# Reordering TensorE's work at the head of a pipelined transformer loop: state sums and first scores ahead of three turns

### What does this kernel compute?

```python
for l in range(6):
    q, k, v = proj(Wq[l], bq[l]), proj(Wk[l], bk[l]), proj(Wv[l], bv[l])
    Qp, Kp = favor_phi(q, omega[l]), favor_phi(k, omega[l])     # exp features
    # chunks of 128 tokens
    kv_pre = cumsum(Kc^T Vc) - own                              # state of past chunks
    scores = where(tril, Qc Kc^T, 0)
    num = scores Vc + Qc kv_pre
    den = scores.sum(-1) + Qc ks_pre
    a = num / (den + eps)
    h1 = layer_norm(out + a Wo[l] + bo[l])
    out = layer_norm(h1 + relu(h1 W1[l] + bf1[l]) W2[l] + bf2[l])
```

### Which lines change?

On TensorE the sums over past chunks (`attend_state`) and the first half of the scores now stand directly behind `attend_chunks`; the turns of h1, x and the keys follow. The first product's low parts stand behind both of its high parts, and the turn of attention ahead of the product. ScalarE copies the attention sums ahead of h1. Five steps change banks: XD, VP and W2 from 6 to 5, W1b and QP from 5 to 6. (HT stays in 6.) VectorE and GpSimd keep their order.

```diff
-STEADY = [("AVM", 1, (4, 5)), ("HT", 2, (6,)), ("KT", 0, (7,)), ("SC0", 0, (0, 1, 2, 3)), ("XD", 3, (6,)),
-          ("W1b", 2, (5,)), ("T", 1, (4,)), ("W1a", 2, (7,)), ("VP", -1, (6,)), ("SC1", 0, (0, 1, 2, 3)), ("AT", 1, (4,)),
-          ("QP", -1, (5,)), ("KP", -1, (7,)), ("W2", 2, (6,)), ("WO", 1, (4,)), ("LQK", -1, (0, 1, 2, 3)), ("KV", 0, (7,))]
+STEADY = [("AVM", 1, (4, 5)), ("SC0", 0, (0, 1, 2, 3)), ("HT", 2, (6,)), ("XD", 3, (5,)), ("KT", 0, (7,)),
+          ("T", 1, (4,)), ("W1b", 2, (6,)), ("W1a", 2, (7,)), ("VP", -1, (5,)), ("SC1", 0, (0, 1, 2, 3)), ("AT", 1, (4,)),
+          ("QP", -1, (6,)), ("KP", -1, (7,)), ("W2", 2, (5,)), ("WO", 1, (4,)), ("LQK", -1, (0, 1, 2, 3)), ("KV", 0, (7,))]
@@ TensorE
                 def layers(it):
                     if full_task(it - 1):
                         attend_chunks(it - 1)
-                    if full_task(it - 2):
-                        h1_by_feature(it - 2)
-                    if any_task(it):
-                        keys_by_token(it)
-                    if full_task(it - 1):
                         attend_state(it - 1)
                     if full_task(it):
                         scores(it, 0)
+                    if full_task(it - 2):
+                        h1_by_feature(it - 2)
                     if feeds(it - 3):
                         x_by_feature(it - 3)
+                    if any_task(it):
+                        keys_by_token(it)
                     if it == -1:
                         logit_tables()
                         feature_tables()
-                    if full_task(it - 2):
-                        first_product(it - 2, "W1b", (2, 3))
-                        first_product_low(it - 2, "W1b", (2, 3))
                     if full_task(it - 1):
                         attention_by_token(it - 1)
                     if full_task(it - 2):
+                        first_product(it - 2, "W1b", (2, 3))
                         first_product(it - 2, "W1a", (0, 1))
+                        first_product_low(it - 2, "W1b", (2, 3))
                         first_product_low(it - 2, "W1a", (0, 1))
@@ ScalarE
                         last.then_inc(q_read, 1)
+                    if full_task(it - 1):
+                        attn_copy(it - 1)
                     if full_task(it - 2):
                         h1_hi(it - 2)
                         h1_exact(it - 2)
-                    if full_task(it - 1):
-                        attn_copy(it - 1)
                     if any_task(it):
                         keys_by_token(it)
```

### What does the profiler show before the change?

One profiled execution on the slowest core, in us unless ns is written; L12 is line 12 of the kernel. 1 busy time (PEld: TensorE's weight loads), 2 busy tenths in 40 slices (PEclk: granted clock), 3 DMA queues, 4 the chain that ended last, 5 costly groups with the idle time before them and its releaser, 6 DMA issues.

```text
span 340.7 us, 15257 instructions; the slowest of 8 cores (338.0 to 340.7 us)
## 1 busy us (share of the span) xinstructions
PE 319.9 (94%) x6407; PEld 268.0 (79%) x6407; DVE 244.6 (72%) x565; ACT 216.7 (64%) x465; POOL 155.0 (45%) x233
## 2 busy tenths in 40 slices
PE   7878999999999999999999999999999988899993
PEld 7656888788888788887888887888878767578773
DVE  5657678678778678878778877777868476747565
ACT  2545776866876776876776885786675775353340
POOL 3602546624736534744543664562645352045232
PEclk9999999999999999999999999999999999999997
DMA  6102200120100120200011101012500000000000
GB/s 151 71 7 90 66 5 2 33 57 12 66 4 2 35 63 5 64 4 17 19 64 33 35 5 35 2 64 55 131 5 4 1 2 4 2 4 0 1 3 31
DMA packets 4535, 10.67 MB, mean 31 GB/s; under 512 B 652, under 2 KB 2004, under 8 KB 4468
## 3 DMA queue, kind: packets, MB, share of 16 engines
q1 hardware_dynamic: 3936, 9.33, 9.2%
q10 hardware_dynamic: 532, 0.37, 0.4%
HBM read 9.44 MB, written 0.26 MB: 28 GB/s over the span
## 4 chain that ended last, share of the span: by engine, by line
PE 84%; issue 5%; DVE 4%; ACT 3%; POOL 3%; POOLq 0%; DVEq 0%; ACTq 0%
PE banks L667 12%; PE banks L518 11%; PE banks L489 11%; PE banks L604 7%; PE banks L589 7%; PE banks L647 6%; PE banks L597 6%; PE banks L538 4%; PE banks L622 3%; PE banks L654 3%; PE banks L613 3%; PE banks L566 3%; PE banks L554 2%; PE banks L571 1%; PE banks L473 1%
## 5 line engine op out<-in xcount | busy, mean ns | idle before, releaser
L1383 DVE TENSOR_TENSOR scores_masked<-banks,causal 128x1024 f32<-128x1024 f32 x88 | 103.7, 1218 | 23.4 <-PE banks L489 21.5
L1780 POOL TENSOR_TENSOR ln_rstd<-ln_var_eps,minus_half 128x2 f32<-128x2 f32 x22 | 15.5, 706 | 73.9 <-DVE ln_var_eps L1403 73.7
L518 PE MATMUL banks<-scores_masked,v_padded 128*32 128x128 f32 x1408 | 45.4, 274 | 2.6 <-issue 2.2
L489 PE MATMUL banks<-phi_q_by_parity,phi_k 32*64 32x256 f32 (+1 forms) x1408 | 42.2, 334 | 2.5 <-ACT phi_q L1071 1.1
L667 PE MATMUL banks<-w_ffn,ff_feat 128*128 128x128 f32 x352 | 43.8, 276 | 0.4 <-ACT ff_feat L1136 0.4
L1054 ACT ACTIVATE lines_squares<-banks,b_qk 128x256 f32<-128x256 f32 x92 | 36.1, 474 | 9.7 <-PE banks L571 9.7
L667 PEld LDWEIGHTS banks<-w_ffn,ff_feat 128*128 128x128 f32 x352 | 41.3, 192 | 1.3 <-issue 0.6
L518 PEld LDWEIGHTS banks<-scores_masked,v_padded 128*32 128x32 f32 x1408 | 38.3, 110 | 4.2 <-issue 4.2
L1136 ACT ACTIVATE ff_feat<-banks,tables_by_feature 128x256 f32<-128x256 f32 x88 | 36.6, 479 | 4.8 <-PE banks L654 3.3
L489 PEld LDWEIGHTS banks<-phi_q_by_parity,phi_k 32*64 32x64 f32 x1408 | 27.7, 131 | 13.1 <-issue 3.9
L1071 ACT ACTIVATE phi_q<-banks 128x512 f32<-128x512 f32 x22 | 13.2, 598 | 35.2 <-PE banks L589 35.2
(11 more groups left out here) (155 smaller groups left out, 730.4 us busy)
## 6 DMA issues: line engine op xcount, KB each, us to landing
w_ffn<-packed_w_ffn SPq DMA_DIRECT2D x6, 512.0 KB, 4.1
layer_rows<-packed_layer_rows SPq DMA_DIRECT2D x5, 512.0 KB, 3.8
w_attn<-packed_w_attn SPq DMA_DIRECT2D x5, 256.0 KB, 2.5
x_in_tok<-x SPq DMA_DIRECT2D x4, 128.0 KB, 4.9
q_int<-packed_q_int SPq DMA_DIRECT2D x1, 384.0 KB, 5.8
q_bias_rows<-packed_q_bias SPq DMA_DIRECT2D x1, 384.0 KB, 7.0
layer_rows<-packed_layer_rows SPq DMA_DIRECT2D x1, 320.0 KB, 6.3
out<-x_tok SPq DMA_DIRECT2D x2, 128.0 KB, 1.8
```

The costliest lines, as they stand in the source:

```text
L489: return nc.tensor.matmul(P[where, g, CH * at:CH * at + CH * (halves.stop - halves.start)], k, q.rearrange("p h a i -> p (h a i)"), start= ...
L518: ins = nc.tensor.matmul(attn_bank(f)[to:to + 32, CH * s:CH * s + CH], VP[:, buf, s, 8 * f + 2 * g + par, :], SM[:, f, g, 1 - s, :, par, : ...
L1383: nc.vector.tensor_tensor(SM[:, f, 2 * pair:2 * pair + 2].rearrange("p g s h a i -> p g s (h a i)"), by_chunk_, MASK[:, :, :, :, :].rearra ...
```

### How fast was the old version?

| what | value |
|---|---|
| time, median of 3 runs | 341.29 us (341.11 to 342.69) |
| profiled execution | 342.46 us, span of its slowest core 340.7 us |
| TensorE busy | 319.9 us, 94% |
| VectorE busy | 244.6 us, 72% |
| ScalarE busy | 216.7 us, 64% |
| GpSimd busy | 155.0 us, 45% |
| chain that ended last | TensorE 84%, issue 5%, VectorE 4%, ScalarE 3%, GpSimd 3% |

### What was expected?

TensorE was taken to bound the loop; late ScalarE copies would eat the saved switch and add 20 x 0.1 = 2 us, less shorter mask waits, giving 342.4 us, range 337.6 to 346.5 (faster 0.32, same 0.28, slower 0.40).

### What happened to the run time?

New time over old: 1.0173, so slower.

The changed kernel takes 349.39 us (median of 4 runs, 346.80 to 371.03) against 341.31 us of the kernel before. The ratio is 1.0173, 95% interval 1.0124 to 1.0223. So the change costs 1.7%. The forecast of 342.4 us (337.6 to 346.5) was too low.

A forecast was written before the change was run, and what follows sets the result against it.

The forecast's parts named there:

- TensorE is the limit in the loop: Loop: the chain of waits is matmul behind matmul, about 12.1 us an iteration, with nearly all TensorE idle time gone.
- One switch between matmuls in row groups and full ones disappears: TensorE, turns of h1, x and keys together: saves 0.1 to 0.2 us; alone 2 to 4 us over some 20 iterations.
- ScalarE's copies come too late: ScalarE in the loop: h1's turn begins at 188.11, not 186.63; the exact x copy ends at 191.14.
- W1b waits a little for the exact h1 copy: First feed-forward product: W1b takes the bank the exact h1 copy empties at 189.61, so it waits a little; no size given.
- the value product starts near 191.2 in place of 191.05: Value product in the loop: had slack before at 191.05, now starts near 191.2 after the exact x copy ending at 191.14.
- about 0.1 us is added in most iterations: Loop: late copies eat the saved switch and add about 0.1 us in most iterations.
- The size: Whole loop: 20 iterations times 0.1 us gives 2 us added, before what the shorter mask waits give back.
- Less what the shorter mask waits give back: Loop total: shorter mask waits return part of the 2 us added; no size given.

### Why was the prediction wrong?

The main cause of the measured outcome: in the changed kernel the turn (transposition) of h1 stands behind the first scores. ScalarE's copies of h1 start later for it, and the first half of the first feed-forward product, W1b, takes the bank that the exact copy of h1 empties. So TensorE waits 0.2 to 0.3 us for that copy in most iterations, 0.23 us on average on the core that was summed. With the turn of h1 moved back ahead of the scores, and nothing else, the ratio to the kernel before fell from 1.0173 (1.0124 to 1.0223) to 1.0041 (1.0004 to 1.0078). With the turn of the keys, and not that of h1, put ahead of the scores, which pushed the turn of h1 a further 0.68 us back, it rose to 1.0348 (1.0254 to 1.0442) and the wait to 0.69 us. That ScalarE's copies are executed strictly in order is seen in each timeline: in the changed kernel the high copy of h1, the exact one and that of the keys start at 152.33, 152.79 and 153.24. The Trainium skill, TensorE: Matmul & The Clock Gate, section "Architectural detail: the array is 16× 32×32, not 1× 128×128", says the same of ScalarE's queue (strict first in, first out); the trace agrees.

Step by step:

- TensorE is the limit in the loop, with nearly no idle time: right. The kernel before took 12.4 us an iteration (12.1 said) with no weight load waiting for ScalarE, so a wait that appears there is paid nearly in full.
- One switch between matmuls in row groups and full ones disappears, worth 0.1 to 0.2 us: right in kind, and in size where nothing else waits. The turns of h1, x and keys took 0.98 us an iteration before and take 0.83 us (0.20, 0.19 and 0.44) in the changed kernel where nothing else waits. On average they take 0.90 us, so only 0.08 us came in; in some iterations the turn of x waits 0.15 us for VectorE's normalised x. The weight loads behind such a switch show 0.17 to 0.20 us of idle time. The Trainium skill, TensorEngine Tiling (Array Packing), section "Key Properties", says that a change of the tiling mode drains the engine; the trace agrees.
- ScalarE's copies come too late: right in kind, and the times of the copies were forecast well. The turn of h1 was said to begin 3.37 us behind the start of the sums over own keys (188.11 less 184.74) and began 3.49 us behind it (151.85 less 148.36). From the start of the turn to the end of the exact h1 copy pass 1.50 us, as said, and to the end of the exact x copy 2.90 us, 3.03 us said.
- W1b waits a little for the exact h1 copy, the value product starts near 191.2 in place of 191.05, and so about 0.1 us is added in most iterations: this is the step that failed. It priced the wrong wait. The value product never waits for the x copy: no weight load of it does on any of the eight cores between 60 and 240 us, and in the iteration shown it begins 0.11 us behind that copy with no idle time ahead. The wait that counts is the one at W1b, which was named and given no size. It is paid with 0.23 us an iteration, and W1a, the second half, loses 0.08 us more in the same way, as it takes the bank of the keys' turn and begins 0.05 us behind the keys' copy.
- Even for the value product the price was too low. What must not come too late is a weight load, and that of the value product lay at 190.93 in the kernel before, 0.12 us ahead of its first matmul at 191.05, with which the end of the copy was compared. Against the weight load the same reckoning gives about 0.26 us. An iteration did grow by 0.26 us (12.38 to 12.64 us), but that the two agree is chance, as the growth is made up of other terms.
- The size: over 18 iterations 0.26 us are 4.7 us and not 2 us; the median span of the cores grew by 4.4 us in the profiled executions (3.6 us over all runs).
- Less what the shorter mask waits give back: the time shows nothing of it. In the changed kernel both halves of the scores take 1.79 in place of 1.67 us and the state sums 0.60 in place of 0.54, partly since the first scores catch up with ScalarE's exponentials where the state sums are half as long (0.33 us in one iteration of four), and partly with idle time for which the profile shows no releaser. Against these 0.18 us stand 0.13 us that went from the sums over own keys, and those came with the new banks.
- The range ended at 346.5 us. The 4.4 us of the loop alone give 345.7 us, inside it. The rest is the slowest core, which the prediction gave no term: it stood 4.3 us above the median core in the changed kernel (347.67 against 343.4 us) and 2.7 us in the kernel before (341.31 against 338.6 us, its profiled cores).

The other parts of the change are not the main cause. The kernel before with the new banks alone took 342.18 us, ratio 0.9977 (0.9938 to 1.0016). With the changed order, but h1's bank freed one copy earlier, the kernel took 349.28 us, ratio 1.0162 (1.0073 to 1.0250): the same wait appeared at the next bank, 0.25 us ahead of the product's second half.

Between the kernel with h1's turn moved back and the kernel before 0.4% are left. There the first product is 0.11 us longer in an iteration, and in every iteration its second half begins 0.05 us behind the copy of the keys, whose turn still stands behind the scores. What stays open is how much of this would go with the keys' turn ahead of the scores as well, and how much with the low parts of W1b between the two halves again; neither was run alone. Open too is what decides where the idle time without a releaser falls.

### What carries over to other kernels?

Where one engine has no idle time and another serves it through a chain of copies, what counts is when the chain's first input is made, not which of its links is waited for: freeing one link moves the wait to the next. A turn that feeds another engine should go ahead of work whose consumer has time. To judge whether an operand or a bank comes too late, take the start of the weight load that needs it, not that of the matmul, and price every such point on the way: the first one that is late sets the cost. Do not expect the chain of waits to show gaps shorter than a matmul's modelled end.

### What did the runs show that I had not expected?

- A wait that the profile puts down to nothing moves when other things change. The sums over own keys stood idle for 0.6 to 0.8 us in one iteration of four in the kernel before on core 6 (2.6 us in 4 times), and for 0.3 to 0.6 us on core 4; with other banks and the same order it was gone on core 4 (2.06 to 1.93 us), and in the changed kernel it came once on core 6 (0.5 us). One such wait is as large as the effect of a reorder on two or three iterations, so a single iteration is a poor measure.
- The distance from the turn of h1 to the first product was 1.55 us in two different orders, to within a hundredth in all 16 iterations of core 4, against 2.2 to 2.4 us in the kernel before: a chain through another engine can be recognised by a distance that does not move when the work between its ends is changed.
- One core in the untouched last part fell to the 0.50 clock for some 5 to 10 us and lost up to 3.9 us there, about as much as the change cost a typical core.
